# Attention and mixture-of-experts layer on one core: four stages put into one block, with the first score products ahead of the overflow decision

## Chip, cores and metric

The kernel runs on one core of one Trainium2 chip. The metric is the device time of one execution in microseconds (us). The engines are TensorE (PE, with its weight loads shown apart as PEld), VectorE (DVE), ScalarE (ACT), GpSimd (POOL) and SyncE (SP, which here only issues DMAs).

## What is computed

One transformer layer over 8 sequences of 1024 tokens of width 128, in 32-bit floats:

```python
x = layernorm(x + attention(x, w_qkv, w_proj, b_proj))      # 16 heads of width 8, softmax over 1024 keys
x = layernorm(x + ffn(x, ...))                              # shared SiLU branch + 8 GELU experts, top 2 of 8 by sigmoid router
```

The attention part is

```python
q, k, v = split(x @ w_qkv); q = q * 8 ** -0.5
attn = softmax(q @ k.T); out = attn @ v
```

The kernel leaves out softmax's subtraction of the row maximum where a bound on the scores shows that no exponential can overflow.

## The kernel before, in words

The program is written engine by engine. A `Block` holds one function per engine. At the end of a block every engine passes a barrier (it drains, GpSimd gathers the others' signals and releases them) and branches into its part of the next block. There are three blocks:

1. **Projection** (lines 270 to 430). For each of the 8 sequences TensorE makes k, q (line 306) and v (line 313), ScalarE copies them out of PSUM (lines 360, 367) and writes `bound` (line 351), the product of |q| with the largest |k|, which SyncE stores into spare rows of `q_rows` in device memory (line 277). TensorE sums `bound` by head (line 327), VectorE takes maxima (line 401). Ahead of all this TensorE multiplies `ident` by itself `PROJECT_WARM_UP` times (line 296). At the end VectorE compares the largest bound with `SAFE` (`above`, line 408), TensorE sums over heads (line 333), and VectorE writes the count as an integer into `loose` (line 410).
2. **Overflow fallback** (lines 453 to 540). SyncE, TensorE, VectorE and GpSimd each load `loose` from SBUF into a register (lines 467, 498, 520, 538) and skip a long body if it is zero. With these inputs it is zero: none of the body runs. The body is written through `rounds`, that is, first round, a loop, last round, each with its four groups unrolled.
3. **Attention and tail** (from line 710). `score_triple(k)` makes three 128x512 score tiles into three PSUM banks (line 820), reading 32-row slices of `k_sb` and `q_sb`. ScalarE takes the exponential of the three banks in one instruction (line 911) into the ring `p_sb`, and counts `exps`. `weigh` multiplies v with four of these tiles (line 837). Two triples fit in PSUM: triple k waits for `exps >= k - 1`. There are 683 triples. Then comes the feed-forward tail, whose products are at lines 1049 to 1079.

The semaphores of the first two blocks belong to those blocks. `p_sb` takes SBUF that `bound` and other buffers of the projection used.

Of the kernel before, what the change touches and what calls it, by code (L numbers as in the profile page):

```python
# [12 lines left out]
P = 128  # L13
# [3 lines left out]
PROJECT_WARM_UP = 5  # L17
# [55 lines left out]
def seq_postln_moe_kernel(nc: bass.Bass, xT, x, w_qkv, w_proj, b_proj, router_wT, router_bias,  # L73
# [32 lines left out]
    with ExitStack() as top:  # L106
# [88 lines left out]
        v_out = sem("v_out")  # L195
        v_ready = sem("v_ready")
# [32 lines left out]

        def widen_v(pool, it, u):  # L230

            src = v_all[:, bass.ds(it, 1), u].rearrange("p o t (j d) -> p (o t) j d", j=GROUP)
            pool.tensor_copy(v_w[:, u, :, :, 0:D], src).then_inc(v_ready, 1)  # L233

        with ExitStack() as ctx:
            w_sb = sb("w_sb", [C, 3 * C], ctx=ctx)
            x_sb = sb("x_sb", [C, 2, N], ctx=ctx)
            w_in = sem("w_in", ctx)
            x_in = [sem(f"x_in{i}", ctx) for i in range(2)]
# [8 lines left out]
            k_abs_out = sem("k_abs_out", ctx)  # L248
            bound_out = sem("bound_out", ctx)

            bound_mm = sem("bound_mm", ctx)
            bound_max = sem("bound_max", ctx)
            b_step = sem("b_step", ctx)
            above_out = sem("above_out", ctx)
            above_mm = sem("above_mm", ctx)
            loose_out = sem("loose_out", ctx)
            h_one = sem("h_one", ctx)
            h_done = sem("h_done", ctx)
            head_out = sem("head_out", ctx)
            qk_mm = sem("qk_mm", ctx)  # L260
            v_mm = sem("v_mm", ctx)
            qk_out = sem("qk_out", ctx)
            id_one = sem("id_one", ctx)
            id_done = sem("id_done", ctx)
# [3 lines left out]
            block = ctx.enter_context(nc.Block())  # L268

            @block.sync  # L270
            def _(sp):
# [20 lines left out]
            @block.tensor  # L292
            def _(pe):
# [41 lines left out]
            @block.scalar  # L335
            def _(act):
# [37 lines left out]
            @block.vector  # L374
            def _(dve):
# [36 lines left out]
            @block.gpsimd  # L412
            def _(pool):
# [18 lines left out]
        with ExitStack() as ctx:  # L432
            mx = sb("mx", [P, 2, NT, GROUP], ctx=ctx)
# [4 lines left out]
            qk_in = sem("mqk_in", ctx)  # L438
            q_again = sem("q_again", ctx)
            s_mm = sem("ms_mm", ctx)  # L440
            s_max = sem("ms_max", ctx)
            m_tr = sem("m_tr", ctx)
            m_split = sem("m_split", ctx)
            m_zero = sem("m_zero", ctx)
            m_step = sem("m_step", ctx)
            m_store = sem("m_store", ctx)
            TILES = GROUP * NT
            LOADED = 2 * GROUP * 16
            s_ps = psum[:, 0:4, :].rearrange("p (s b) n -> p s (b n)", s=2)
            t_ps = psum[:, 4:6, :].rearrange("p b n -> p (b n)")  # L450
            block = ctx.enter_context(nc.Block())

            @block.sync
            def _(sp):
# [9 lines left out]
                for u in range(2):  # L464
                    sp.wait_ge(shift_stored[u], B // 2 * 16)
                    sp.wait_ge(q_in[u], 16)
                with sp.If(sp.value_load(loose[:], min_val=0, max_val=HEADS) > 0):
                    rounds(sp, B, body)
# [7 lines left out]
            @block.tensor  # L476
            def _(pe):
                def body(b, first, last):
                    for g in range(GROUP):
                        u = g % 2  # L480
                        pe.wait_ge(qk_in, count(b, GROUP * LOADED, (g + 1) * LOADED))
                        for i in range(TILES):
                            j, t = divmod(i, NT)
                            rows = slice(ROWS * j, ROWS * j + D)

                            wait(pe, s_max, count(b, GROUP * TILES, g * TILES + i - 1))
                            for c in range(CH):
                                mm = pe.matmul(s_ps[:, i % 2, c * NC:(c + 1) * NC],
                                               qm[rows, t * P:(t + 1) * P],
                                               km[rows, c * NC:(c + 1) * NC], start=True, stop=True)  # L490
                            mm.then_inc(s_mm, 1)
                        pe.wait_ge(s_max, count(b, GROUP * TILES, (g + 1) * TILES))

                        wait(pe, m_split, count(b, GROUP, g))
                        for t in range(NT):
                            mm = pe.transpose(t_ps[0:GROUP, t * P:(t + 1) * P], mx[:, u, t, :], ident[:])
                        mm.then_inc(m_tr, 1)
# [3 lines left out]
            @block.vector  # L501
            def _(dve):
                chain = Chain(dve, m_step)

                def body(b, first, last):
                    chain.begin(b, first)
                    for g in range(GROUP):
                        u = g % 2
                        for i in range(TILES):
                            j, t = divmod(i, NT)  # L510
                            dve.wait_ge(s_mm, count(b, GROUP * TILES, g * TILES + i + 1))
                            dve.tensor_reduce(mx[:, u, t, j:j + 1], s_ps[:, i % 2], AX.X,
                                              ALU.max).then_inc(s_max, 1)
                        dve.wait_ge(m_tr, count(b, GROUP, g + 1))

                        wait(dve, m_store, count(b, 64, 16 * g))
                        chain.step(dve.tensor_copy(shift[:, 0], t_ps[0:GROUP]))
                        chain.step(dve.tensor_tensor(low, t_ps[0:GROUP], shift[:, 0], ALU.subtract))
                        dve.tensor_copy(shift[:, 1], low).then_inc(m_split, 1)
                with dve.If(dve.value_load(loose[:], min_val=0, max_val=HEADS) > 0):  # L520
                    for u in range(2):
                        dve.wait_ge(shift_stored[u], B // 2 * 16)
                    dve.memset(shift[:].bitcast(F32), 0.0).then_inc(m_zero, 1)
                    dve.wait_ge(m_zero, 1)
                    rounds(dve, B, body)

            @block.gpsimd
            def _(pool):
                def body(b, first, last):
# [4 lines left out]
                    for g in range(GROUP):  # L534
                        pool.wait_ge(m_split, count(b, GROUP, g + 1))
# [174 lines left out]
        with ExitStack() as ctx:  # L710
# [3 lines left out]
            scores = sem("scores")  # L714
# [7 lines left out]
            UNITS = ITS * STEPS * GROUP  # L722
            TRIPLES = -(-UNITS // TRIPLE)
# [5 lines left out]
            def units_of(k):  # L729

                return range(TRIPLE * k, min(TRIPLE * (k + 1), UNITS))

# [49 lines left out]
            def gpsimd_attention(pool):  # L782
                pool.memset(neg_half[:], -0.5).then_inc(consts, 1)
                pool.memset(before[:], 1.0).then_inc(consts, 1)
                pool.wait_ge(consts, 2)
# [3 lines left out]
                def body(b, first, last):  # L789
                    n = (b - 1) * CH  # L790
                    for u in range(2):
# [15 lines left out]
            def tensor_attention(pe):  # L807

                def score_triple(k):

                    wait(pe, exps, k - 1)
                    for i in units_of(k):
                        s, j = divmod(i, GROUP)
                        it, s = divmod(s, STEPS)
                        (u, c), t = divmod(s // NT, CH), s % NT
                        if j == 0 and c == 0 and t == 0:
                            pe.wait_ge(q_in[u], 16 * (it + 1))
                            pe.wait_ge(k_in[u], K_LOADS * (it + 1))
                        rows = slice(ROWS * j, ROWS * (j + 1))
                        mm = pe.matmul(psum[:, i % (2 * TRIPLE)], k_sb[rows, u, t * P:(t + 1) * P].bitcast(F32R),  # L820
                                       q_sb[rows, u, c * NC:(c + 1) * NC].bitcast(F32R),
                                       start=True, stop=True)
                    mm.then_inc(scores, 1)
# [72 lines left out]
            def scalar_attention(act):  # L896
                for k in range(TRIPLES):
# [10 lines left out]

                    wait(act, pv, (units[-1] - P_RING) // GROUP + 1)
# [4 lines left out]
            def vector_attention(dve):  # L914
# [361 lines left out]
```

## Time and profile before

| | |
|---|---|
| three timed executions | 1290.72, 1295.45, 1295.06 us (median 1295.06) |
| the profiled execution | 1292.43 us, its span 1290.8 us |
| mean granted TensorE clock of the profiled execution | 0.992 |
| TensorE busy | 1241.1 us, 96% of the span |
| ScalarE busy | 1065.1 us, 83% |
| VectorE, GpSimd busy | 470.8 us (36%), 97.0 us (8%) |

Times within the span count from its start. A row of the timeline gives start, duration, engine, line, operation, tiles and shapes, and in square brackets the idle time ahead of it and what ended it. An engine name with a q (POOLq, DVEq, PEldq) is the engine's sequencer: register loads, branches and semaphore work, which is not counted as busy.

### The profile page before, as it was taken

The numbers are of one execution on the slowest core, as the hardware profiler recorded it, in microseconds if no ns is written. First come the engines' busy times: TensorE is split into PE (matmuls) and PEld (weight loads), VectorE is DVE, ScalarE is ACT, GpSimd is POOL, SyncE is SP. The second block draws the span as 40 slices with busy tenths as digits, with TensorE's granted clock in tenths as the row PEclk, the third lists the DMA queues.
The fourth block names the chain that finished last, engine by engine and source line by source line (L and its number), as shares of the span: only waits on it lengthen the run. The fifth ranks groups of instructions, "written<-read, shape, count | busy, mean of one in ns | idle before, by whom it ended". The sixth has DMA issues, their size and how long they took to land.

```text
span 1290.8 us, 19975 instructions
## 1 busy us (share of the span) xinstructions
PE 1241.1 (96%) x7964; PEld 486.4 (38%) x7964; DVE 470.8 (36%) x1306; ACT 1065.1 (83%) x935; POOL 97.0 (8%) x108
## 2 busy tenths in 40 slices
PE   8779999999999999999999999999999999999997
PEld 5422223223323322323232323232323656666664
DVE  4302003222322332232232314222232687767765
ACT  5579999999999999999999999999998343433332
POOL 1000000000000100000000000000000121111111
PEclk9979999999999999999999999999999999999999
DMA  6505202311402131041123112212111233332430
GB/s 233 188 20 163 70 29 63 102 38 30 136 30 63 54 115 39 29 129 36 38 77 117 38 30 99 67 38 95 41 35 65 79 134 148 115 146 115 147 139 25
DMA packets 48385, 108.25 MB, mean 84 GB/s; under 512 B 7456, under 2 KB 26784, under 8 KB 46240
## 3 DMA queue, kind: packets, MB, share of 16 engines
q1 hardware_dynamic: 47136, 102.72, 24.2%
q10 hardware_dynamic: 1152, 4.19, 1.0%
q8 instruction: 65, 1.06, 0.4%
q14 instruction: 32, 0.26, 0.1%
HBM read 73.08 MB, written 33.82 MB: 83 GB/s over the span
## 4 chain that ended last, share of the span: by engine, by line
PE 53%; ACT 28%; issue 11%; DVE 2%; POOL 0%; POOLq 0%; ACTq 0%; DVEq 0%
ACT p_sb L911 28%; PE psum L837 19%; PE psum L820 11%; PE psum L1049 9%; PE psum L1071 7%; PE psum L1068 2%; PE psum L845 1%; PE psum L558 1%; PE psum L574 1%; DVE act_h L1158 1%; PE psum L1079 0%; DVE o_t L1166 0%; PE psum L551 0%; DVE st L588 0%; PE psum L567 0%
## 5 line engine op out<-in xcount | busy, mean ns | idle before, releaser
L911 ACT ACTIVATE p_sb<-psum 128x1536 f32<-128x1536 f32 (+1 forms) x683 | 919.6, 1617 | 10.7 <-PE psum L820 10.7
L837 PE MATMUL psum<-p_sb,v_w 128*32 128x512 f32 x4096 | 547.2, 606 | 0.1
L820 PE MATMUL psum<-q_sb,k_sb 32*128 32x512 f32 x2048 | 345.2, 497 | 31.5 <-ACT p_sb L911 22.8
L820 PEld LDWEIGHTS psum<-q_sb,k_sb 32*128 32x128 f32 x2048 | 128.9, 182 | 500.4 <-ACT p_sb L911 482.4
L1049 PE MATMUL psum<-parts,w_hi 128*128 128x512 f32 x384 | 178.6, 546 | 0.0
L1133 ACT ACTIVATE act_h<-psum 128x512 f32<-128x512 f32 x128 | 76.4, 597 | 122.0 <-PE psum L1049 120.3
L947 DVE COPY o_sb<-psum 128x512 f32<-128x512 f32 x64 | 44.3, 692 | 360.8 <-PE psum L837 360.8
L1071 PE MATMUL psum<-act_h,e 128*128 128x512 f32 x256 | 130.9, 594 | 1.0 <-DVE act_h L1158 0.8
L837 PEld LDWEIGHTS psum<-p_sb,v_w 128*32 128x32 f32 x4096 | 80.6, 108 | 126.9 <-issue 125.9
L1049 PEld LDWEIGHTS psum<-parts,w_hi 128*128 128x128 f32 x384 | 71.0, 189 | 71.1 <-issue 67.6
L950 DVE RECIPROCAL r_sb<-psum 128x16 f32<-128x16 f32 x64 | 16.5, 258 | 219.3 <-PE psum L845 219.3
L682 POOL TENSOR_TENSOR rstd<-ve,neg_half 128x4 f32<-128x4 f32 x32 | 38.9, 1214 | 606.4 <-DVE ve L599 606.4
L1049 PE MATMUL psum<-parts,w_lo 128*128 128x512 f32 x192 | 75.8, 395 | 0.0
L1124 ACT ACTIVATE sig<-psum 128x512 f32<-128x512 f32 x32 | 19.1, 597 | 53.8 <-PE psum L1049 53.8
L1071 PEld LDWEIGHTS psum<-act_h,e 128*128 128x128 f32 x256 | 47.3, 188 | 15.3 <-DVE act_h L1158 3.6
L1158 DVE TENSOR_TENSOR act_h<-act_h,qk_all 128x512 f32<-128x512 f32 x64 | 46.0, 731 | 16.2 <-ACT act_h L1133 15.9
L233 POOL COPY v_w<-va 128x256 f32<-128x256 f32 x32 | 12.7, 399 | 509.2 <-PE psum L837 498.2
L845 PE MATMUL psum<-ident,o_sb 128*128 128x128 f32 x256 | 42.0, 287 | 0.0
L1049 PEld LDWEIGHTS psum<-parts,w_lo 128*128 128x128 f32 x192 | 36.1, 188 | 8.7
L306 PE MATMUL psum<-x_sb,w_sb 128*128 128x512 f32 x64 | 34.2, 665 | 5.2 <-DMA x_sb<-in_xT 3.8
L360 ACT ACTIVATE qk_all<-psum 128x1024 f32<-128x1024 f32 x16 | 16.4, 1025 | 21.4 <-PE psum L306 20.9
L605 DVE TENSOR_TENSOR u<-psum,x_t 128x512 f32<-128x512 f32 x16 | 11.0, 690 | 63.0 <-PE psum L558 63.0
(101 smaller groups left out, 718.7 us busy)
## 6 DMA issues: line engine op xcount, KB each, us to landing
q_sb<-q_rows SPq DMA_DIRECT2D x32, 512.0 KB, 3.6
qk_all<-comb_rows SPq DMA_DIRECT2D x8, 2048.0 KB, 7.3
q_rows<-parts SPq DMA_DIRECT2D x24, 512.0 KB, 5.0
k_rows<-parts SPq DMA_DIRECT2D x24, 512.0 KB, 5.0
k_sb<-k_rows SPq DMA_DIRECT2D x128, 96.0 KB
q_sb<-comb_rows SPq DMA_DIRECT2D x8, 1024.0 KB, 4.4
k_sb<-comb_rows SPq DMA_DIRECT2D x8, 1024.0 KB, 6.6
x_sb<-in_xT ACTq DMA_DIRECT2D x8, 512.0 KB, 5.9
```

The lines of the kernel that those rows point to most:

```text
L306: mm = pe.matmul(qk_ps[:, s, c * NC:(c + 1) * NC], w_sb[:, s * C:(s + 1) * C], x_sb[:, u, c * NC:(c + 1) * NC], start=True, stop=True)
L682: pool.tensor_tensor(rstd_2[:, which], ve_2[:, which], neg_half[:], ALU.pow).then_inc(std_out[which], 1)
L820: mm = pe.matmul(psum[:, i % (2 * TRIPLE)], k_sb[rows, u, t * P:(t + 1) * P].bitcast(F32R), q_sb[rows, u, c * NC:(c + 1) * NC].bitcast(F32 ...
L837: mm = pe.matmul(psum[32 * j:32 * j + 32, 6 + o % 2], v_w[:, u, t, j, :], p_sb[:, (first_unit + j) % P_RING, :], start=(t == 0), stop=(t = ...
L845: mm = pe.transpose(psum[:, 6 + o % 2, t * P:(t + 1) * P], o_sb[:, o % 2, t * P:(t + 1) * P], ident[:])
L911: act.activation(p_sb[:, at:at + len(units), :], psum[:, bank:bank + len(units), :], ACT.Exp).then_inc(exps, 1)
L947: dve.tensor_copy(o_sb[:, o % 2], psum[:, 6 + o % 2]).then_inc(o_out, 1)
L1049: mm = pe.matmul(psum[:, H_BANKS[n % 4]], w[:, cols], x_part[:, u % 2], start=(i == 0), stop=(i == 2))
L1068: mm = pe.matmul(y, s2[:, s], gated[:, s], start=(s == 0), stop=False)
L1071: mm = pe.matmul(y, e2[:, n - 1], act_h[:, (n - 1) % 4], start=False, stop=(n == E))
L1133: act.activation(act_h[:, e % 4], psum[:, H_BANKS[(2 * SB + e) % 4]], ACT.Gelu).then_inc(gelu_out, 1)
L1158: dve.tensor_tensor(act_h[:, e % 4], act_h[:, e % 4], comb_of(u, e), ALU.mult).then_inc(scaled, 1)
```

## The change

- All stages stand in one block. The barriers and branches between the stages are gone. Each engine runs projection, fallback, attention and tail in one stream, and waits that the barriers had covered are written out (`loose_out` ahead of each load of `loose`, `shift_stored` ahead of ScalarE's second and third exponential, and a few more).
- After its last bound sum TensorE makes two 128x512 products of `ident` and `qk_all` into bank 0 (`BOUND_WARM_UP`), then the first two score triples (`AHEAD = 2`), and only then the product that gives `loose`. `PROJECT_WARM_UP` goes from 5 to 8.
- ScalarE does not look at `loose`. It waits for `shifts_final`, which GpSimd signals with the write of `neg_half` right behind its own short branch.
- The fallback bodies of TensorE and VectorE are one group in a loop of 32, in place of the three unrolled parts. If the fallback ran, it would make the first two triples anew.

```diff
-PROJECT_WARM_UP = 5
+PROJECT_WARM_UP = 8
+BOUND_WARM_UP = 2
...
+        def scores_of(pe, k):
+
+            for i in units_of(k):
+                s, j = divmod(i, GROUP)
+                it, s = divmod(s, STEPS)
+                (u, c), t = divmod(s // NT, CH), s % NT
+                if j == 0 and c == 0 and t == 0:
+                    pe.wait_ge(q_in[u], 16 * (it + 1))
+                    pe.wait_ge(k_in[u], K_LOADS * (it + 1))
+                rows = slice(ROWS * j, ROWS * (j + 1))
+                mm = pe.matmul(psum[:, i % (2 * TRIPLE)], k_sb[rows, u, t * P:(t + 1) * P].bitcast(F32R),
+                               q_sb[rows, u, c * NC:(c + 1) * NC].bitcast(F32R),
+                               start=True, stop=True)
+            return mm
...
                 unrolled(B // 2, body)
+                pe.wait_ge(qk_out, 2 * B)
+                for _ in range(BOUND_WARM_UP):
+                    pe.matmul(psum[:, 0], ident[:], qk_all[:, 0, 0, 0:NC], start=True, stop=True)
+                pe.wait_ge(v_out, B)
+                for k in range(AHEAD):
+                    scores_of(pe, k).then_inc(scores, 1)
                 pe.wait_ge(above_out, 1)
                 pe.matmul(b_ps[0:1, 0:1], ones_h[:], above[:], start=True, stop=True).then_inc(above_mm, 1)
...
-            block = ctx.enter_context(nc.Block())
...
+                pe.wait_ge(loose_out, 1)
                 with pe.If(pe.value_load(loose[:], min_val=0, max_val=HEADS) > 0):
-                    rounds(pe, B, body)
+                    with pe.Fori(0, GROUPS) as g:
+                        group(g)
+                    pe.wait_ge(q_again, 32)
+                    for k in range(AHEAD):
+                        mm = scores_of(pe, k)
+                    mm.then_inc(scores_again, 1)
...
+                pool.wait_ge(loose_out, 1)
                 with pool.If(pool.value_load(loose[:], min_val=0, max_val=HEADS) > 0):
                     rounds(pool, B, body)
                     pool.wait_ge(m_store, GROUPS * 16)
+                    pool.wait_ge(scores_again, 1)
+                pool.memset(neg_half[:], -0.5).then_inc(shifts_final, 1)
...
-                    wait(pe, exps, k - 1)
...
+                    if k >= AHEAD:
+                        pe.wait_ge(exps, k - 1)
+                        scores_of(pe, k).then_inc(scores, 1)
...
             def scalar_attention(act):
+                act.wait_ge(shifts_final, 1)
...
+                    if k in (1, 2):
+                        act.wait_ge(shift_stored[k - 1], B // 2 * 16)
...
             @block.tensor
             def _(pe):
+                tensor_project(pe)
+                tensor_fallback(pe)
                 tensor_tail(pe, tensor_attention(pe))
```

What stands on TensorE between the last bound sum and the skip over the fallback, before. `block` barriers are what the name with `barrier` stands for, `loose` is the decision:

```order
L327 MATMUL psum<-bound,head_of 16x512 [waits bound_max,bound_out]
L327 MATMUL psum<-bound,head_of 16x512
L333 MATMUL psum<-above,ones_h 1x1 [waits above_out]
L235 UNCONDITIONAL_BRANCH
L476 UNCONDITIONAL_BRANCH [waits barrier_Pool_Activation_PE_DVE_SP_release]
L498 TENSOR_LOAD loose
L498 ISA x2
L498 COMPARE_AND_BRANCH
```

The same place now:

```order
L351 MATMUL psum<-bound,head_of 16x512 [waits bound_max,bound_out]
L351 MATMUL psum<-bound,head_of 16x512
L358 MATMUL psum<-qk_all,ident 128x512 [waits qk_out]
L358 MATMUL psum<-qk_all,ident 128x512
L252 MATMUL psum<-q_sb,k_sb 128x512 [waits k_in0,q_in0,v_out]
L252 MATMUL psum<-q_sb,k_sb 128x512 x5
L363 MATMUL psum<-above,ones_h 1x1 [waits above_out]
L522 TENSOR_LOAD loose [waits loose_out]
L522 ISA x2
L522 COMPARE_AND_BRANCH
```

Two products and six score matmuls came in ahead of the product that gives `loose`, and the branch through the barrier went.

ScalarE at the change from projection to attention, before:

```order
L367 ACTIVATE va<-psum 128x256 [waits v_mm]
L367 ACTIVATE va<-psum 128x256 x3
L235 UNCONDITIONAL_BRANCH
L1232 UNCONDITIONAL_BRANCH [waits barrier_Pool_Activation_PE_DVE_SP_release]
L911 ACTIVATE p_sb<-psum 128x1536 [waits scores] x5
```

and now:

```order
L396 ACTIVATE va<-psum 128x256 [waits v_mm]
L396 ACTIVATE va<-psum 128x256 x3
L933 ACTIVATE p_sb<-psum 128x1536 [waits scores,shifts_final]
L933 ACTIVATE p_sb<-psum 128x1536 [waits shift_stored0,scores]
L933 ACTIVATE p_sb<-psum 128x1536 [waits shift_stored1,scores]
L933 ACTIVATE p_sb<-psum 128x1536 [waits scores] x2
```

The branch through the barriers is replaced by the waits on `shifts_final` and on the last two stores of `bound`.

## Rows read from the trace of the kernel before

**Rows 1.** The page: the span, and busy time, share and instructions of the engines

```profile
span 1290.8 us, 19975 instructions
PE 1241.1 (96%) x7964; PEld 486.4 (38%) x7964; DVE 470.8 (36%) x1306; ACT 1065.1 (83%) x935; POOL 97.0 (8%) x108
```

**Rows 2.** Groups by line, 80 to 990 us: busy, mean ns, idle before

```profile
L911 ACT ACTIVATE p_sb<-psum 128x1536 f32<-128x1536 f32 x676 | 910.3, 1619 | 0.8 <-PE psum L820 0.8
```

**Rows 3.** Timeline of ScalarE, 56 to 79 us

```profile
59.99 1.18 ACT L367 ACTIVATE va<-psum 128x256 f32<-128x256 f32 x4
70.03 5.48 ACT L911 ACTIVATE p_sb<-psum 128x1536 f32<-128x1536 f32 x4 [8.86 <-PE psum L820]
76.31 1.45 ACT L911 ACTIVATE p_sb<-psum 128x1536 f32<-128x1536 f32 x1 [0.80 <-PE psum L820]
78.61 1.45 ACT L911 ACTIVATE p_sb<-psum 128x1536 f32<-128x1536 f32 x1 [0.85 <-PE psum L820]
```

**Rows 4.** Timeline, 60 to 72 us: the decision, and the first work after it

```profile
62.66 0.15 DVE L410 CAST loose<-psum 1x1 int32<-1x1 f32 x1 [0.28 <-PE psum L333]
69.01 0.10 POOL L783 MEMSET neg_half<- 128x4 f32 x1 [53.44 <-POOLq L432]
```

**Rows 5.** Lines 538, 520, 467, 498 (loading `loose`, and skipping) and 432 (barrier)

```profile
L538 POOLq TENSOR_LOAD <-loose x1: 500/500/500, 63.0 to 63.0; - x1
...
L538 POOLq COMPARE_BRANCH  x1: 45/45/45, 63.8 to 63.8; - x1
...
L520 DVEq COMPARE_BRANCH  x1: 67/67/67, 64.0 to 64.0; - x1
...
L467 SPq COMPARE_BRANCH  x1: 50/50/50, 64.8 to 64.8; - x1
...
L498 PEldq COMPARE_BRANCH  x1: 4458/4458/4458, 64.2 to 64.2; - x1
...
L432 POOLq DRAIN  x1: 41/41/41, 64.0 to 64.0; - x1
L432 SPq DRAIN  x1: 38/38/38, 65.3 to 65.3; - x1
L432 DVEq DRAIN  x1: 59/59/59, 66.9 to 66.9; - x1
```

**Rows 6.** Timeline of TensorE, 59 to 79 us

```profile
60.14 0.63 PE L327 MATMUL psum<-bound,head_of 128*16 128x512 f32 x2 [0.59 <-ACT bound L351]
...
69.19 1.22 PE L820 MATMUL psum<-q_sb,k_sb 32*128 32x512 f32 x6 [6.58 <-PEq L432]
...
75.47 0.80 PE L820 MATMUL psum<-q_sb,k_sb 32*128 32x512 f32 x3
76.20 1.94 PE L837 MATMUL psum<-p_sb,v_w 128*32 128x512 f32 x8
78.06 0.50 PE L820 MATMUL psum<-q_sb,k_sb 32*128 32x512 f32 x3
78.50 1.06 PE L837 MATMUL psum<-p_sb,v_w 128*32 128x512 f32 x8
```

**Rows 7.** Stretch 73.5 to 78.0: us, busy PE, PEld, DVE, ACT, POOL, clock, DMA

```profile
73.50:78.00 4.50, 4.50 (x22) 0.69 (x19) 0.00 (x0) 3.46 (x3) 0.00 (x0) 0.50 0.00 0
```

**Rows 8.** Timeline, start of the program

```profile
1.55 2.51 PE L296 MATMUL psum<-ident 128*128 128x128 f32 x10 [1.55 <-POOL ident L417]
...
5.38 5.90 PE L306 MATMUL psum<-x_sb,w_sb 128*128 128x512 f32 x8 [1.32 <-DMA w_sb<-in_w_qkv]
...
8.95 0.34 PEld L306 LDWEIGHTS psum<-x_sb,w_sb 128*128 128x128 f32 x1 [0.52 <-issue]
9.20 1.02 ACT L360 ACTIVATE qk_all<-psum 128x1024 f32<-128x1024 f32 x1 [6.10 <-PE psum L306]
...
10.26 0.19 PEld L306 LDWEIGHTS psum<-x_sb,w_sb 128*128 128x128 f32 x1 [0.24 <-issue]
```

**Rows 9.** The page: instruction queue 8, packets, MB, share

```profile
q8 instruction: 65, 1.06, 0.4%
```

More of the change, by code:

```diff
@@ L195, in seq_postln_moe_kernel @@
         v_out = sem("v_out")
+        scores = sem("scores")
+        scores_again = sem("scores_again")
+        shifts_final = sem("shifts_final")
         v_ready = sem("v_ready")
@@ L228, in load_k, with units_of @@
                              k_rows[bass.ds(g * GROUP + j, 1)].rearrange("h r n -> (h r) n")).then_inc(k_in[u], 16)
+        UNITS = ITS * STEPS * GROUP
+        TRIPLES = -(-UNITS // TRIPLE)
+        AHEAD = 2
+        def units_of(k):
+            return range(TRIPLE * k, min(TRIPLE * (k + 1), UNITS))
+        def scores_of(pe, k):
[11 more added lines that the diff above has]
+            return mm
         def widen_v(pool, it, u):
@@ L237, in seq_postln_moe_kernel @@
             x_sb = sb("x_sb", [C, 2, N], ctx=ctx)
-            w_in = sem("w_in", ctx)
-            x_in = [sem(f"x_in{i}", ctx) for i in range(2)]
+            w_in = sem("w_in")
+            x_in = [sem(f"x_in{i}") for i in range(2)]
             k_abs = sb("k_abs", [C, 2], ctx=ctx)
@@ L247, in seq_postln_moe_kernel @@
             above = sb("above", [HEADS, 1], ctx=ctx)
[L248 to L264, printed above, removed]
+            k_abs_out = sem("k_abs_out")
+            bound_out = sem("bound_out")
+            bound_mm = sem("bound_mm")
+            bound_max = sem("bound_max")
+            b_step = sem("b_step")
+            above_out = sem("above_out")
+            above_mm = sem("above_mm")
+            loose_out = sem("loose_out")
+            h_one = sem("h_one")
+            h_done = sem("h_done")
+            head_out = sem("head_out")
+            qk_mm = sem("qk_mm")
+            v_mm = sem("v_mm")
+            qk_out = sem("qk_out")
+            id_one = sem("id_one")
+            id_done = sem("id_done")
             qk_ps = psum[:, 0:4, :].rearrange("p (s b) n -> p s (b n)", s=2)
@@ L474, in _ @@
                     sp.wait_ge(q_again, 32)
[L476 to L497, printed above, removed]
-                with pe.If(pe.value_load(loose[:], min_val=0, max_val=HEADS) > 0):
-                    rounds(pe, B, body)
@@ L501, in _, with tensor_fallback, group @@
[L501 to L519, printed above, removed]
+            def tensor_fallback(pe):
+                def group(g):
+                    pe.wait_ge(qk_in, count(g, LOADED, LOADED))
+                    for i in range(TILES):
+                        j, t = divmod(i, NT)
+                        rows = slice(ROWS * j, ROWS * j + D)
+                        pe.wait_ge(s_max, count(g, TILES, i - 1 + MAX_LEAD))
+                        for c in range(CH):
+                            mm = pe.matmul(s_ps[:, i % 2, c * NC:(c + 1) * NC],
+                                           qm[rows, t * P:(t + 1) * P],
+                                           km[rows, c * NC:(c + 1) * NC], start=True, stop=True)
+                        mm.then_inc(s_mm, 1)
+                    pe.wait_ge(s_max, count(g, TILES, TILES + MAX_LEAD))
+                    pe.wait_ge(m_split, count(g, 1, SPLIT_LEAD))
+                    for t in range(NT):
+                        mm = pe.transpose(t_ps[0:GROUP, t * P:(t + 1) * P], mx[:, t, :], ident[:])
+                    mm.then_inc(m_tr, 1)
+                pe.wait_ge(loose_out, 1)
+                with pe.If(pe.value_load(loose[:], min_val=0, max_val=HEADS) > 0):
+                    with pe.Fori(0, GROUPS) as g:
[4 more added lines that the diff above has]
+                    mm.then_inc(scores_again, 1)
@@ new lines, in vector_fallback, with group @@
+            def vector_fallback(dve):
+                def group(g):
+                    for i in range(TILES):
+                        j, t = divmod(i, NT)
+                        dve.wait_ge(s_mm, count(g, TILES, i + 1))
+                        dve.tensor_reduce(mx[:, t, j:j + 1], s_ps[:, i % 2], AX.X,
+                                          ALU.max).then_inc(s_max, 1)
+                    dve.wait_ge(m_tr, count(g, 1, 1))
+                    dve.tensor_copy(shift[:, 0], t_ps[0:GROUP]).then_inc(m_step, 1)
+                    dve.wait_ge(m_step, count(g, 2, 1))
+                    dve.tensor_tensor(low, t_ps[0:GROUP], shift[:, 0], ALU.subtract).then_inc(m_step, 1)
+                    dve.wait_ge(m_step, count(g, 2, 2))
+                    dve.tensor_copy(shift[:, 1], low).then_inc(m_split, 1)
+                    dve.wait_ge(m_store, count(g, 16, 16))
+                dve.wait_ge(loose_out, 1)
@@ L523, in _, with gpsimd_fallback @@
                     dve.memset(shift[:].bitcast(F32), 0.0).then_inc(m_zero, 1)
+                    dve.memset(mx[:], 0.0).then_inc(s_max, MAX_LEAD)
+                    dve.memset(low[:, 0:1], 0.0).then_inc(m_split, SPLIT_LEAD)
                     dve.wait_ge(m_zero, 1)
-                    rounds(dve, B, body)
-            @block.gpsimd
-            def _(pool):
+                    dve.wait_ge(s_max, MAX_LEAD)
+                    dve.wait_ge(m_split, SPLIT_LEAD)
+                    with dve.Fori(0, GROUPS) as g:
+                        group(g)
+            def gpsimd_fallback(pool):
                 def body(b, first, last):
@@ L782, in gpsimd_attention @@
             def gpsimd_attention(pool):
-                pool.memset(neg_half[:], -0.5).then_inc(consts, 1)
                 pool.memset(before[:], 1.0).then_inc(consts, 1)
-                pool.wait_ge(consts, 2)
+                pool.wait_ge(shifts_final, 1)
+                pool.wait_ge(consts, 1)
                 pool.affine_select(out=before[:], in_=before[:], compare_op=ALU.is_gt, fill=0.0, base=0,
@@ L790, in body @@
                     n = (b - 1) * CH
+                    if not first:
+                        pool.wait_ge(v_out, b + 1)
                     for u in range(2):
@@ L809, in score_triple @@
                 def score_triple(k):
-                    wait(pe, exps, k - 1)
[L812 to L823, printed above, removed]
+                    if k >= AHEAD:
+                        pe.wait_ge(exps, k - 1)
+                        scores_of(pe, k).then_inc(scores, 1)
                 def weigh(it, s):
@@ L1224, in _ @@
             def _(sp):
+                sync_project(sp)
+                sync_fallback(sp)
                 sync_attention(sp)
@@ L1238, in _ @@
             def _(dve):
+                vector_project(dve)
+                vector_fallback(dve)
                 vector_attention(dve)
```

55 lines of the change are left out of this document (25 added, 30 removed).

## The prediction

> **What bounds the kernel now.** I read the page first: TensorE is busy 96% of the span and ScalarE 83% [rows 1], which does not say who leads. The groups by line over the attention stage do: 676 exponentials take 910.3 us of a 910 us stretch, and ScalarE idles 0.8 us there in all [rows 2]. So from about 79 us to 990 us ScalarE runs without a break, and the tail behind it runs on TensorE. Neither is touched by the change. What the change can do is move the time at which this unbroken run of exponentials begins, and every microsecond won there passes to the end.
>
> Then I read ScalarE's timeline around that beginning. It ends its projection work at 61.2 us and starts its first exponential at 70.03, after 8.86 us of idleness; four exponentials take 5.48 us, so one costs 1.37; then it idles 0.80 and 0.85 us more, and from 78.61 it runs through [rows 3]. The decision, `loose`, is written at 62.66 + 0.15 = 62.81, and the first thing any engine does after it is at 69.01 [rows 4]. So 6.2 us go between decision and attention, and after that TensorE needs 0.8 us for a score triple.
>
> The sequencers' rows show where these 6.2 us go [rows 5]. GpSimd begins to load `loose` at 63.0, 0.2 us after it is written (barrier), the load takes 0.50, the branch is at 63.8, and its barrier drain at 64.0: 1.0 us in all. SyncE and VectorE branch at 64.8 and 64.0 and reach their drains 0.5 and 2.9 us later. TensorE's branch takes 4.46 us by itself, 64.2 to 68.6. The barrier waits for TensorE, so its jump over the fallback sets the start of attention.
>
> **The change part by part.**
>
> *Decision.* The last bound sum is at 60.14 and takes 0.63 [rows 6]. Behind it now stand two 32-bit 128x512 products. In the projection such a product runs as two passes; a pass at full clock has a pitch of 0.19 + 0.24 = 0.43 us [rows 8], so four passes are 1.7 us, from about 60.6 to 62.3. Then six score matmuls, three of which have a pitch of 78.50 − 78.06 = 0.44 at full clock [rows 6]: 0.9 us, to 63.2. Their inputs are long loaded, and v is out at 61.2. Before, VectorE's cast began at 62.66, 0.28 us after its last work and behind a tiny product that takes little over 0.2 us; the product could start at about 62.43. It now starts at 63.2, so `loose` comes 0.77 us later, at 63.6. VectorE's maxima run beside the new products and don't move.
>
> *Release.* GpSimd waits for `loose` directly. Load, register work and branch took 1.0 us before (63.0 to 64.0) and its code is as short now; 0.1 us of memset [rows 4] and some 0.2 for the two semaphore hops bring ScalarE's first exponential to 63.6 + 1.3 = 64.9. It finds both first triples in PSUM. The third exponential, which needs a new triple, can start at 64.9 + 2.8 = 67.7. Before it started at 70.03 + 2.8 = 72.8. That is **5.1 us** earlier. The waits on `shift_stored` cost nothing: SyncE, which waited for both stores before its own load, was already at its branch at 64.8 [rows 5].
>
> *TensorE's own skip.* This hides only if triple 2 is ready by 67.7. TensorE waits for the first exponential's end (66.3) anyway, and needs 0.8 us, so it may come back from its branch as late as 66.9, 3.3 us after `loose`. Load and register work are 1.1 of that; the jump may take 2.2. Unknown is how long the shorter jump takes. Bounds: SyncE's 0.5 us and the 4.46 of before [rows 5]. What differs is the distance. I counted instructions, with four (two loads, two matmuls) for a 32-bit product: TensorE jumps over 3,420 before, VectorE over some 580, SyncE over 140, GpSimd over under 30, and the times rise in that order, 4.5, 2.9, 0.5, 0.1. Now TensorE jumps over 325, VectorE over 80. Queue 8 brings 65 packets of 1.06 MB in all while TensorE runs about 16,000 instructions [rows 1, 9], so a packet is about 250 instructions. SyncE's jump is the nearest in price if the target is in the next packet already fetched: I count the branch at about instruction 540 and the target at about 870 of the stream, that is, packet 2 and packet 3 when counted from 0. I take 0.5 us, hidden. The Trainium skill ("Runtime: NRT & Kernel Launch", "Instruction fetch mechanics") states that a taken branch whose target is outside the current two-page window forces a fetch before execution goes on. Rows 5 agree for the long jumps. By that rule the short one is free or costs the full stall by where the page edges lie, which is the first rival below.
>
> *Clock in the ramp.* Before, TensorE entered attention at half clock, 1.2 GHz (0.50 in the stretch 73.5 to 78.0, fully busy [rows 7]), after 6.6 us of idleness, and came back to 2.4 GHz at 78.06, where a triple drops from 0.80 to 0.50 us and a `weigh` pair from 1.94 to 1.06 [rows 6]. ScalarE's idles of 0.80 and 0.85 belong to this. Now TensorE is idle from about 63.4 to 66.3 and little busy until 67.7, so I expect a spell at half clock again, but a shorter one. Of the 1.65 us between 0 and all may be won; I take **0.5**.
>
> *Start.* Ten passes of warm-up take 2.51 us, 0.25 each, from 1.55 to 4.06, then 1.3 us of idleness until the weights land [rows 8]. Three more products are six passes, 1.5 us, to 5.57: they fill the gap and overrun it by 0.2. The first real passes run at pitch 0.34 + 0.52 = 0.86, twice the 0.43 of 10.26 [rows 8], so the half clock lasts there until 9.8 in spite of a page that shows no throttle. If the clock had been up throughout 5.38 to 9.8, 4.4 us of passes would take 2.2. ScalarE's first copy waits for them (9.20), and the projection is a chain of the two engines from there, with the x loads issued from inside it, so a shift is kept. Gain between −0.2 (nothing but the overrun) and 2.0; I take **1.2**, a clock that rises about 1.5 us after the first pass.
>
> *The rest at nothing:* looped fallback bodies never run; GpSimd's waits on `v_out` are satisfied by 61.2; the second barrier was hidden behind TensorE's branch. GpSimd's `before` mask and VectorE's waits are covered by VectorE's idleness up to its first attention copy.
>
> **Sum:** 5.1 + 0.5 + 1.2 = 6.8 us off the profiled 1292.43, 1285.6. That execution was 2.6 us under the median of the three runs and 1.3 under their mean. I place the new median half-way between 1285.6 and 1295.06 − 6.8 = 1288.3: **1287.0**.
>
> **Rivals.**
> 1. *TensorE's jump still fetches.* For it: 325 instructions are more than one packet, and the next packet must be there already. Then the branch takes up to 4.46 us: `loose` 63.6 + 1.1 + 4.5 = 69.2, triple 2 ready at 70.0, third exponential 2.8 us earlier than before instead of 5.1. With 0 for the ramp and 1.2 for the start, 4.0 in all: 1289.8. Chance 0.15.
> 2. *The start gains nothing.* The clock rises no earlier, or the x loads, not TensorE, pace the projection later. Then 5.6 − 0.2 = 5.4: 1288.4. Chance 0.2.
> 3. *Slower: the half clock stays long in attention.* A triple and its share of `weigh` cost TensorE 0.73 + 0.75 x 1.86 = 2.1 us at half clock (75.47 to 76.20 to 78.06 [rows 6]) against ScalarE's 1.35. Each 2.1 us at half clock then lose 0.8. It decides from about 18 us on (6.8 / 0.8 x 2.1), and 25 us would give 1290 + 6, so 1296. Against it: TensorE was fully busy at half clock before and came back after 4.5 us of that. Chance 0.03.
>
> My forecast has 0.62, with a range of its own of 1284 to 1289.5. Edges: low, start 2.0, ramp 1.65 and jump hidden from the profiled time, 1292.4 − 8.8 = 1283.6, and some scatter below; high, rival 1 and scatter of the runs (4.7 us between the three). Range 1283 to 1291. A change of 0.5%, 6.5 us, is about what can be told from none; 6.8 stands just above it. Faster by over 0.5%: 0.57; within: 0.41; slower: 0.02.
>
> **What would show it.** ScalarE's first exponential about 1.3 us after `loose`, and `loose` about 0.8 us later against the last bound sum; GpSimd's branch short; TensorE's branch at line 522 at 0.5 us or under, in place of 4.46; triple 2 ready before the second exponential ends; ScalarE idle between exponentials 1.65 us or less; passes at pitch 0.43 before 8 us. A branch over 2.2 us, or a pitch of 0.86 up to 9.8 again, would each prove its term wrong, and an idle sum above 3 us would be rival 3.

## Result, and the profile after

The changed kernel takes 1284.82 us in the median (1282.88 to 1287.3, 7 runs) against 1290.72 for the kernel before (1288.02 to 1295.74, 7 runs); the ratio is 0.995, with a 95% interval of 0.9934 to 0.9965. Two later comparisons of the same two kernels, on two chips, gave 0.9937 [0.9924, 0.995] and 0.9944 [0.993, 0.9958]. So it is faster, by 0.5 to 0.6%, 6 to 8 us. The profiled execution has a span of 1283.2 us against 1290.8, 7.6 us less.

The page shows that the change lies at the beginning alone. ScalarE's exponentials take what they took (919.6 us, the group's mean 1617 ns); its idleness ahead of them fell from 10.7 us to 5.3. First the kernel before, then the changed one:

```profile
L911 ACT ACTIVATE p_sb<-psum 128x1536 f32<-128x1536 f32 (+1 forms) x683 | 919.6, 1617 | 10.7 <-PE psum L820 10.7
```

```profile
span 1283.2 us, 19984 instructions
...
L933 ACT ACTIVATE p_sb<-psum 128x1536 f32<-128x1536 f32 (+1 forms) x683 | 919.6, 1617 | 5.3 <-POOL neg_half L572 3.4
```

ScalarE's timeline (start, duration, what, and in brackets the idle time ahead) answers to [rows 3], with its first copy of the projection at the head, which answers to the 9.20 of [rows 8]:

```profile
7.53 1.02 ACT L389 ACTIVATE qk_all<-psum 128x1024 f32<-128x1024 f32 x1 [4.42 <-PE psum L330]
...
57.76 1.19 ACT L396 ACTIVATE va<-psum 128x256 f32<-128x256 f32 x4
62.38 2.79 ACT L933 ACTIVATE p_sb<-psum 128x1536 f32<-128x1536 f32 x2 [3.43 <-POOL neg_half L572]
66.54 2.79 ACT L933 ACTIVATE p_sb<-psum 128x1536 f32<-128x1536 f32 x2 [1.37 <-PE psum L252]
69.56 25.80 ACT L933 ACTIVATE p_sb<-psum 128x1536 f32<-128x1536 f32 x19 [0.23 <-PE psum L252]
```

The unbroken run now begins with the fifth exponential at 69.56. Before it began with the sixth at 78.61; the sixth now stands at 69.56 + 1.35 = 70.91, 7.7 us earlier, which is the whole difference of the spans. Two exponentials start on GpSimd's signal, as the change meant. Then ScalarE waits 1.37 us for triple 2.

TensorE and VectorE around the decision, to be read against [rows 4] and [rows 6]:

```profile
57.91 0.64 PE L351 MATMUL psum<-bound,head_of 128*16 128x512 f32 x2 [0.59 <-ACT bound L380]
58.38 1.88 PE L358 MATMUL psum<-qk_all,ident 128*128 128x512 f32 x4
...
60.01 0.14 DVE L436 TENSOR_SCALAR above<-b_all 16x1 f32<-16x1 f32 x1
...
60.19 0.73 PE L252 MATMUL psum<-q_sb,k_sb 32*128 32x512 f32 x6
...
60.85 0.18 PE L363 MATMUL psum<-above,ones_h 16*1 16x1 f32 x2
61.08 0.15 DVE L438 CAST loose<-psum 1x1 int32<-1x1 f32 x1 [0.92 <-PE psum L363]
62.24 0.10 POOL L572 MEMSET neg_half<- 128x4 f32 x1 [48.74 <-issue]
...
65.70 1.22 PE L252 MATMUL psum<-q_sb,k_sb 32*128 32x512 f32 x6 [4.66 <-ACT p_sb L933]
```

`above` is there at 60.15, and its product waits for the scores until 60.85. The product ends at 61.03, and from there to 65.70 the array idles. The first exponential ended at about 63.8, so it isn't ScalarE that held TensorE. It is its own branch (line 522: sequencer's durations in ns, and start):

```profile
L522 PEldq COMPARE_BRANCH  x1: 3362/3362/3362, 62.3 to 62.3; - x1
```

3.36 us, against 4.46 before [rows 5]. GpSimd's branch takes 0.045 us as before. So in this execution the first rival's mechanism was at work.

The granted clock (column behind POOL) was 0.50, 1.2 GHz, from 62.6 to 69.4, and the array was busy 3.70 of these 6.80 us; then it was back at 2.4 GHz:

```profile
62.60:69.40 6.80, 3.70 (x17) 0.99 (x17) 0.00 (x0) 5.36 (x4) 0.26 (x1) 0.50 0.03 7
69.60:75.00 5.40, 5.28 (x44) 1.22 (x36) 0.00 (x0) 5.40 (x4) 0.00 (x0) 1.00 0.00 0
```

### The profile page after: what moved, and what is told of

Its sections match the earlier page's. It is cut to its first block, busy times and chain, and to the rows that moved or that the text cites. A ratio compares the mean times of both kernels' runs of the same rounds, so it can differ in the third digit from the quotient of the medians.

```text
span 1283.2 us, 19984 instructions
## 1 busy us (share of the span) xinstructions
PE 1239.3 (97%) x7974; PEld 486.9 (38%) x7974; DVE 470.4 (37%) x1306; ACT 1065.2 (83%) x935; POOL 97.0 (8%) x108
## 4 chain that ended last, share of the span: by engine, by line
PE 55%; ACT 28%; issue 12%; DVE 3%; DMA 2%; SPq 0%; POOLq 0%; POOL 0%; ACTq 0%; DVEq 0%
ACT p_sb L933 27%; PE psum L856 19%; PE psum L252 11%; PE psum L1072 9%; PE psum L1094 7%; PE psum L1091 2%; PE psum L864 1%; PE psum L330 1%; PE psum L590 1%; PE psum L606 1%; DMA q_rows<-bound 1%; DVE act_h L1181 1%; DMA x_sb<-in_xT 1%; PE psum L1102 0%; PE psum L337 0%
## 5 line engine op out<-in xcount | busy, mean ns | idle before, releaser
L933 ACT ACTIVATE p_sb<-psum 128x1536 f32<-128x1536 f32 (+1 forms) x683 | 919.6, 1617 | 5.3 <-POOL neg_half L572 3.4
L864 PEld LDWEIGHTS psum<-ident,o_sb 128*128 128x128 f32 x256 | 26.8, 140 | 15.8 <-issue 15.5
```

Of the source, the lines that this page charges most:

```text
L864: mm = pe.transpose(psum[:, 6 + o % 2, t * P:(t + 1) * P], o_sb[:, o % 2, t * P:(t + 1) * P], ident[:])
L933: act.activation(p_sb[:, at:at + len(units), :], psum[:, bank:bank + len(units), :], ACT.Exp).then_inc(exps, 1)
```

## The experiments

Each profile is one execution, and three things vary between executions of one kernel: whether the clock falls at TensorE's wait for x near 38 us, how long the array stays at half clock in the ramp, and, as it turned out, the branch. So the profiles tell mechanisms, and the ratios (each against the kernel before on the same chip) tell what they are worth on average. All profiles in one table, times in us; "waits" is ScalarE's idleness between exponentials behind the third:

| kernel | ratio | ScalarE's first copy | last bound sum | TensorE's branch | wait before 3rd exponential | later waits |
|---|---|---|---|---|---|---|
| before | 1 | 9.20 | 60.14 | 4.46 | none | 1.65 |
| changed | 0.9950 | 7.53 | 57.91 | 3.36 | 1.37 | 0.23 |
| e1_pad | 0.9963 | 7.85 | 60.55 | 0.37 | 0 | 1.65 |
| e2_warm5 | 0.9981 | 9.39 | 58.31 | 3.24 | 1.25 | 0.66 |
| e3_bound0 | 0.9948 | 7.54 | 58.74 | 3.53 | 1.38 | 1.85 |
| e4_before_warm8 | 0.9995 | 8.36 | 56.05 | 3.86 | none | 1.14 |
| e5_spread_bound0 | 0.9945 | 7.62 | 56.29 | 0.36 | 0 | 0.80 |
| e6_release_by_pe | 0.9957 | 7.55 | 55.80 | 0.46 | 0 | 0.80 |
| e7_fallback_unrolled | 0.9965 | 7.32 | 55.28 | 3.46 | 1.31 | 2.51 |
| e8_changed_again | 0.9937 | 7.17 | 56.22 | 0.47 | 0 | 2.10 |
| e9_ramp_warm | 0.9921 | 8.63 | 60.38 | 0.37 | 0 | 0 |
| e10_changed_third | 0.9944 | 7.50 | 55.00 | 0.47 | 0 | 0.89 |
| e11_changed_warm5 | 0.9966 | 9.07 | 57.47 | 3.33 | 1.19 | 0.74 |
| e12_before_warm8 | 0.9984 | 7.65 | 55.87 | 3.38 | none | 2.24 |

The clock fell at the x wait in before, changed, e1 (twice, near 32 and 42 us), e3 and e9; these have late last bound sums for their number of warm-up products.

### The jump over TensorE's fallback

**e1_pad.** Waits that are long met, with `PAD = 100`; two of them go into one instruction, so 50 instructions:

```diff
+                        for _ in range(PAD if (it, u) == (2, 1) else 0):
+                            pe.wait_ge(id_done, 1)
                         pe.wait_ge(x_in[u], count(it, 16, 16))
```

Expected:

> The changed kernel, with 50 more instructions that only wait on a semaphore long since set, on TensorE in the projection where it waits for x anyway. The branch over the fallback and its target move 50 instructions on in the stream. Theory A (the jump stalls since its target's packet of instructions is not in yet, because the edge between packets is passed just ahead of the branch): the edge is now passed some 50 instructions earlier, the next packet arrives before the branch, the branch takes under 1 us in place of 3.36, the third exponential follows the second without a gap (1.4 us earlier), and the span is about 1.4 us shorter than that of the changed kernel, 1282. Theory B (a jump over 325 instructions costs its 3.4 us wherever it stands): branch 3.4 us, gap 1.4 us, no gain.

Measured: the branch took 0.37 us, and four exponentials run without a gap, as theory A says:

```profile
L525 PEldq COMPARE_BRANCH  x1: 365/365/365, 64.8 to 64.8; - x1
```

```profile
65.01 5.48 ACT L936 ACTIVATE p_sb<-psum 128x1536 f32<-128x1536 f32 x4 [3.43 <-POOL neg_half L575]
71.29 1.45 ACT L936 ACTIVATE p_sb<-psum 128x1536 f32<-128x1536 f32 x1 [0.80 <-PE psum L253]
73.59 23.02 ACT L936 ACTIVATE p_sb<-psum 128x1536 f32<-128x1536 f32 x17 [0.85 <-PE psum L253]
```

Distance is the same 325 instructions, so distance alone doesn't set the price: theory B falls. That it was the padding that made this branch short isn't shown by this run alone, since the unedited kernel also gave a short one later (e8). The expected gain in time didn't come (0.9963 [0.9949, 0.9978], and a span of 1285.9 us where 1282 was expected). The 50 instructions cost 0.106 us each, 5.3 us in a row, more than the x wait hides: the row of the next k product names `issue` for its 2.71 us of idleness, where the changed kernel's names the DMA (1.93):

```profile
41.02 2.50 PE L333 MATMUL psum<-x_sb,w_sb 128*128 128x512 f32 x4 [2.71 <-issue]
```

This agrees with the Trainium skill ("Runtime: NRT & Kernel Launch", "Instruction fetch mechanics") that a taken branch to a page that isn't in stalls for its fetch; its cost here, 3.0 us more than a branch whose target is in, is from the rows.

**e8_changed_again** and **e10_changed_third**, the changed kernel unedited.

> The changed kernel itself once more, on the same chip as the other three. It gives their level, and a second look at what varies from execution to execution: decision to first exponential 1.15 us, branch 3.4 us and third exponential 1.37 us late if these are fixed; only the times at which the clock falls and rises, and with them ScalarE's idle time in the ramp and the waits in the projection, should differ. Ratio 0.995.

> The changed kernel a third time, as the level for the other three on this chip. Its branch over TensorE's fallback took 3.36 us in one profile and 0.47 in the other: it shows one of the two again. Ratio 0.994 to 0.995.

Measured: 0.9937 and 0.9944, and in both the branch took 0.47 us, without any edit:

```profile
L522 PEldq COMPARE_BRANCH  x1: 470/470/470, 60.4 to 60.4; - x1
```

```profile
60.68 5.48 ACT L933 ACTIVATE p_sb<-psum 128x1536 f32<-128x1536 f32 x4 [3.43 <-POOL neg_half L572]
66.96 1.45 ACT L933 ACTIVATE p_sb<-psum 128x1536 f32<-128x1536 f32 x1 [0.80 <-PE psum L252]
69.56 1.45 ACT L933 ACTIVATE p_sb<-psum 128x1536 f32<-128x1536 f32 x1 [1.14 <-PE psum L252]
71.17 20.25 ACT L933 ACTIVATE p_sb<-psum 128x1536 f32<-128x1536 f32 x15 [0.16 <-PE psum L252]
```

Between 57.0 and 57.9 us, ahead of the branch, queue 8 brought one packet here; in the first profile queue 8 brought none between 28 and 62 us, and one just behind the branch. The e8 row of that stretch (packets, MB, share):

```profile
q8 instruction: 1, 0.02, 12.2%
```

The same holds for every profile. Between 45 us and the branch queue 8 brought one packet in each of the six with a short branch (e1, e5, e6, e8, e9, e10), and none in the four in which the jump over 325 instructions stalled (changed, e2, e3, e11), where it came within 3.3 us behind the start of the branch.

So my prediction's 0.5 us holds in two profiles of three and fails in one; e6_release_by_pe, the same up to its branch, is short too. By my count the branch is about instruction 496 of TensorE's part in the changed kernel and in e6; 489 in e3_bound0 and 484 in the two warm5 kernels, which all stalled; and 537 to 550 in the padded ones, which never did. This fits an edge between packets near the changed kernel's branch, which is argued from these counts and not shown. Why the packet came ahead of the branch in some executions of one and the same program and behind it in another is open.

**e7_fallback_unrolled.**

```diff
-                    with pe.Fori(0, GROUPS) as g:
-                        group(g)
+                    def four(b, first, last):
+                        for j in range(GROUP):
+                            group(b * GROUP + j)
+                    rounds(pe, B, four)
```

> The changed kernel with TensorE's fallback body unrolled as before (first four groups, loop of four, last four), so that the jump goes over some 3,430 instructions in place of 325. Theory A (a jump costs its fetches, not its distance, and the changed kernel's jump fetches too): branch 3.4 to 4.5 us, the third exponential 0 to 1.1 us later, loss under 1.1 us, so the loop as such gave little. Theory B (distance sets the price): branch 4.5 us, and the loop's gain is a full 1.1 us.

Measured: branch 3.46 us, third exponential 1.31 us late; ratio 0.9965 [0.9951, 0.9979], against 0.9937 for e8 on the same chip. A jump over 3,430 instructions costs what the stalled jump over 325 cost, so theory A holds on the price, and distance doesn't matter once the target is out. The kernel before with its warm-up at 8 (e4, e12) says the same of its jump over 3,420 instructions: 3.86 and 3.38 us, where the kernel before had 4.46. In e4, e7 and e12 a queue-8 packet had come ahead of the branch, and the long jump stalled all the same; in the profile of before none had, and two came behind it. The loss in time, 2.4 us between the medians, was larger than both theories' 1.1 us, as e8's short jump was in; the profile accounts for 1.31 of it by the late third exponential, and the rest is not explained. What the loop gives is the chance that the target is in.

### Who releases ScalarE

**e6_release_by_pe.** Behind TensorE's branch:

```diff
+                pe.matmul(b_ps[0:1, 0:1], ones_h[:], above[:], start=True, stop=True).then_inc(pe_back, 1)
...
                 act.wait_ge(shifts_final, 1)
+                act.wait_ge(pe_back, 1)
```

> The changed kernel, with ScalarE also waiting for a tiny product that TensorE issues behind its own branch, so that GpSimd's early release is undone. Theory A (ScalarE's early start covers most of TensorE's jump): first exponential at about 4.6 us behind loose in place of 1.15, the third 2 us later than in the changed kernel, no gap between them; about 2 us slower, 0.9965. Theory B (TensorE's return is what counts, the early start is worth nothing): the third exponential stands where it stands in the changed kernel.

Measured: 0.9957 [0.994, 0.9974], and neither theory as written, as the branch took 0.46 us this time: the first exponential came 1.7 us behind `loose` in place of 1.15, 0.5 us later, and the second to fourth right behind. So with a short jump the early release is worth 0.5 us at the first exponential. The ratio lies 0.0020 above e8's, with overlapping intervals. With the long one it is worth more by the first profile of the changed kernel: TensorE was back at 65.70 and a first exponential then would put the third at 68.5, not 66.54. That case was not run.

### The two products ahead of the decision, and the ramp

**e3_bound0** (`BOUND_WARM_UP = 0`).

> The changed kernel without the two products behind the last bound sum. Theory A (they only delay the decision): loose is written 0.65 us sooner after the last bound sum, about 2.7 us behind it, and everything behind moves with it, 0.65 us won. Theory B (they keep the clock up): TensorE falls to half clock earlier, the first triples of attention run at half clock for longer, and ScalarE's idle time in the ramp grows by 0.5 to 1.5 us, so nothing is won or some lost.

Measured: 0.9948 [0.9933, 0.9963]. `loose` is written 2.67 us behind the start of the last bound sum, 3.32 in the changed kernel: 0.65 us sooner, as theory A says. ScalarE's later waits were 1.85 us against 0.23, as theory B says, though e8 shows 2.10 with the two products. In time nothing can be told apart.

**e5_spread_bound0.** Six padding instructions behind each sequence's v products, and no products behind the bound sum.

> The changed kernel without the two products behind the last bound sum, and with 48 satisfied-wait instructions on TensorE, six behind each sequence's v products, where its sequencer is ahead of the array. Meant as the best version. Theory A: the short branch of e1_pad (0.36 us) and the earlier decision of e3_bound0 (0.65 us) add up, and no padding is felt in the projection: third exponential without a gap, about 2.0 us earlier than in the changed kernel, so about 1283 against a kernel before of 1291. Theory B: the half clock in the ramp takes back what is won (ScalarE idle 1.6 us or more between the later exponentials, as in e1_pad), and it ends level with the changed kernel, 0.995.

Measured: 0.9945 [0.9928, 0.9961], e8 0.9937 on the same chip. Neither theory as written. The short branch is there (0.36), and the third exponential starts 6.54 us behind the last bound sum against 8.63 in the first profile of the changed kernel, the 2 us of theory A; its 1283 was met too (1282.71 against 1290.91). But e8 has the short branch without any edit, and in time the kernel is level with e8, as theory B says, though the waits that remain are 0.80 us and not 1.6.

**e9_ramp_warm.** e5 and, behind the product of the decision, with `RAMP_WARM_UP = 3`:

```diff
+                for _ in range(RAMP_WARM_UP):
+                    pe.matmul(psum[:, 7], ident[:], qk_all[:, 0, 0, 0:NC], start=True, stop=True)
```

> The kernel of e5_spread_bound0 with three more 128x512 products of ident and qk_all, into bank 7, behind the product that gives the decision, where TensorE otherwise idles 2.9 us until the first exponential ends. Theory A (TensorE enters attention at half clock because of this idleness, and that costs ScalarE its 0.8 to 2.1 us of waits between the first exponentials): the clock stays up or is down for less, the waits between exponentials sum to under 0.5 us, and the time is 0.5 to 1.5 us under that of the changed kernel. Theory B (the bursts with gaps behind it bring the clock down all the same, or the products delay triple 2): waits of 0.8 us or more remain, or the third exponential comes late, and nothing is won.

Measured: 1281.5 us, 0.9921 [0.9905, 0.9936], the fastest of all; e10, the changed kernel, has 0.9944 [0.993, 0.9958] on this chip. The medians differ by 2.2 us, more than theory A's 1.5, but the intervals overlap by a little, and e10 differs from e9 in the padding and the two products too; e5, which differs in the three products alone, ran on another chip (0.9945). So the gain is likely and its size uncertain. The profile shows the mechanism of theory A: twenty exponentials without one wait, and the clock at 1.00 from 62.8 to 72 us. Three of the five executions have a mean granted clock of 0.999; no execution of the changed kernel or of another variant is above 0.997.

```profile
64.20 26.97 ACT L939 ACTIVATE p_sb<-psum 128x1536 f32<-128x1536 f32 x20 [2.98 <-POOL neg_half L578]
```

```profile
62.80:65.60 2.80, 2.80 (x8) 1.04 (x6) 0.15 (x1) 1.40 (x2) 0.48 (x3) 1.00 0.22 83
65.60:72.00 6.40, 5.32 (x40) 1.41 (x39) 0.00 (x0) 6.40 (x6) 0.00 (x0) 1.00 0.00 1
```

The span of this profile, 1283.0, holds a fall of the clock at the x wait and a late rise at the start, and its last bound sum is late, at 60.38; that is no part of what e9 adds to e5.

### The start

**e2_warm5, e11_changed_warm5** (the changed kernel with `PROJECT_WARM_UP = 5`) and **e4_before_warm8, e12_before_warm8** (the kernel before with 8).

> The changed kernel with PROJECT_WARM_UP at 5 as before. Theory A (filling the gap before the weights raises the clock before the first product): the first passes run at a pitch of 0.86 us again, ScalarE's first copy starts at about 9.2 in place of 7.5, and the last bound sum comes about 2 us later, near 60. About 2 us slower than the changed kernel. Theory B (the earlier start is lost to the x loads): the last bound sum stays within 0.5 us of 57.9.

> The kernel of e2_warm5 again, beside the changed kernel this time. If the start's three products are worth what the profiles show (ScalarE's first copy at 7.5 in place of 9.3, last bound sum 2 us earlier among profiles in which the clock doesn't fall at the x waits), it is 0.0015 above e10; e2_warm5 alone said 0.003, on another chip than the changed kernel.

> The kernel before with PROJECT_WARM_UP at 8 alone. If the start's gain is its own, it shows here too: first passes at pitch 0.43, ScalarE's first copy near 7.5, last bound sum near 58, and about 2 us off the kernel before (ratio 0.9985). If it needs the rest of the change, nothing moves.

> The kernel of e4_before_warm8 again, beside the rest. Timed it gave 0.9995 though its profile shows the earlier start. If the three products' gain is additive, 0.9985; if it stays above 0.9993, they are worth less without the rest of the change, and the parts don't add up.

Measured: taking the three products away gives 0.9981 [0.9971, 0.9991] and 0.9966 [0.9954, 0.9977]; beside e10's 0.9944 on the same chip the second is 0.0022, 2.8 us. Adding them alone gives 0.9995 [0.9985, 1.0005] and 0.9984 [0.9974, 0.9994]. The profiles agree among themselves: with 5 the first copy is at 9.1 to 9.4 and with 8 at 7.2 to 8.6; among executions without a fall of the clock at the x wait, the last bound sum is at 57.5 to 58.3 with 5 and at 55.0 to 56.3 with 8, 2 us earlier. By its own mark e2 would have spoken for theory B, as its 58.31 is within 0.5 us of 57.9; but the 57.91 of the first profile has a fall of the clock in it and e2 has none. Among profiles of one kind theory A holds, the x loads don't take it back. In time e12 shows it clear of its interval, e4 doesn't, and the intervals of e10 and e11 overlap a little. Whether it is worth a little less without the rest of the change, as 0.9995 hints, can't be told: the second run of the same kernel says 2 us.

The column of the granted clock reads 1.00 from the start of every profile, but the trace's first record of the clock, which sets it to 2.4 GHz, stands at 9.8 us in the kernel before and at 9.3 and 8.5 in e2 and e11, which have its warm-up; it stands at 4.6 in the changed kernel, 7.3 in e4 and 7.5 in e9. This fits the pitch of the passes, 0.86 us ahead of 9.8 and 0.43 behind it in [rows 8].

## Why the prediction came out as it did

The predicted 1287.0 us lies 2.2 above the measured median and the direction was right, but one step failed and two sizes were off. That the sum came close is in part luck: in the profiled pair TensorE's skip cost about 1.1 us more than forecast, and the start and the ramp gave 1.0 and 0.9 us more. In that pair, by the prediction's own terms:

| term | predicted | measured (before to changed, first profile) |
|---|---|---|
| start | 1.2 | 60.14 − 57.91 = 2.23 |
| decision later | −0.77 | −0.65 (3.32 against 2.67 behind the last bound sum) |
| release, to the first exponential | 1.3 behind `loose` | 1.15 |
| release, to the third exponential, net of the decision | 5.1 | (72.8 − 60.14) − (66.54 − 57.91) = 4.03 |
| clock in the ramp | 0.5 | 1.65 − 0.23 = 1.42 |
| sum of start, third exponential and ramp | 6.8 | 7.7 |

- **The bound.** Right: ScalarE's run of exponentials moved as a whole, and 7.7 us at its beginning are 7.6 at the end.
- **Decision and release.** Right within 0.15 us each. The two `shift_stored` waits cost nothing.
- **TensorE's own skip** is the step that failed in this profile. I took 0.5 us by SyncE's jump, and set 2.2 us as the point from which it counts. It took 3.36, triple 2 came 1.37 us late, and the term is 4.03 in place of 5.1. The step took the target to be fetched already; whether it was differs from execution to execution, and two other profiles of the kernel show 0.47. The order of the four jumps by distance, which the prediction leaned on, doesn't price them either: a stalled jump over 325 instructions costs what one over 3,430 does. The first rival, given 0.15, had the mechanism of this profile right. Its price, 4.46, was too high by 1.1; the same jump of the kernel before took 3.86 and 3.38 in e4 and e12.
- **Clock in the ramp** was mis-sized in this pair, 1.42 for 0.5. It is no constant: the waits were 0.23, 2.10 and 0.89 in three profiles of the changed kernel, and 1.65 in the one of before. My 0.5 is within that. The half clock itself came as forecast, and in e9 it stayed away where three products filled the idleness ahead of it. In the third rival the sum is wrong: at its own 0.8 us per 2.1, 25 us at half clock lose 9.5, which is 2.7 beyond the gain of 6.8, not 6. The half clock lasted 6.8 us, so it didn't come to that.
- **Start** was mis-sized: 2.2 for 1.2. The clock was up before the first real product, pitch 0.43 from the first pass on, where I let it rise 1.5 us after the first pass:

```profile
5.50 3.70 PE L330 MATMUL psum<-x_sb,w_sb 128*128 128x512 f32 x8 [0.47 <-DMA w_sb<-in_w_qkv]
```

  Eight passes in 3.70 us, against 5.90 [rows 8]. In e4 and e9 it rose during them (first copy at 8.4 and 8.6), so my 1.2 was the low case. The profiles of e2 and e11 and the time of e12 speak against the second rival.
- The profiled executions lie 7.6 us apart and the medians 5.9, since the kernel before was profiled in an execution 1.7 us above its median of 1290.72. The median of three that I started from, 1295.06, was itself 4.3 above that of seven. The forecast ratio, 1287.0 / 1295.06 = 0.9938, is within the interval of the second and third comparison and just inside that of the first. The forecast time thus started 4.3 us too high and took off 8.1 us, 2.2 more than the 5.9 between the medians.

## What to carry to other kernels

A skipped block costs its engine a fetch of instructions if the target isn't in yet, here 3 us for 325 and for 3,430 instructions alike; let an engine with little code release the work and queue two units of work ahead of the decision, so that the jump lies beside it. Fill TensorE's waits ahead of a dense stage with products that nobody reads, if they delay nothing: the three at the start were worth 2 to 3 us in two comparisons on one chip and 0.6 in a third, the three in the ramp about 2 us by the medians, which is not clear of the noise. When a gain of some us hangs on a stall that depends on where code lies or when the clock rises, profile the same kernel more than once before pricing it.

## What was not expected of the hardware

- The same program's branch took 3.36 us in one profile and 0.47 in two others, and one queue-8 packet arrived behind it or ahead of it accordingly, as in all ten profiles with the jump over 325 instructions. Why it came late in some is open.
- An instruction that waits on a long-set semaphore costs TensorE's sequencer 0.106 us (50 instructions, 5.3 us in e1_pad).
- One fall of the clock near 38 to 44 us, at a wait of 1.9 to 3.4 us, goes with a last bound sum about 2 us later; two profiles of one kernel differ in it (57.91 and 55.00). Waits of 1.6 to 2.0 us at the same place had no fall in e2, e4, e10, e11 and e12.
